# Scores of two 64-wide attention layers as three products of rounded halves, with the halves' lower parts on VectorE and the value copies on ScalarE

## The chip, the cores and the metric

One core of a Trainium2 chip runs the whole program. The metric is the device time of one execution in microseconds (us), and lower is better. The kernel before was timed three times: 2611.3, 2613.22 and 2613.49 us, median 2613.22.

## What is computed

Four graph layers are applied one after the other to 32 graphs of 256 nodes and 256 features, each followed by a residual sum and a layer norm:

- `l0` (called A in the kernel) and `l3` (called D): masked attention with 4 heads of width 64
- `l1` (G): attention of 4 heads of width 256 with tanh scores and a gate
- `l2` (S, stages `b_...`): attention of 8 heads of width 32 with a cosine cut

The change touches A and D alone. For each of them the reference computes

```python
q = split_heads(x @ Wq)
k = split_heads(x @ Wk)
v = split_heads(x @ Wv)
sim = jnp.einsum('bhid,bhjd->bhij', q, k) * scale
sim = jnp.where(adjacency_mask[:, None, :, :], sim, neg)
attn = jax.nn.softmax(sim, axis=-1)
out = jnp.einsum('bhij,bhjd->bhid', attn, v)
```

and then the output product with `Wo`. Everything is fp32, with 256 nodes, 4 heads and 64 features in a head.

## The kernel before

The four layers of a graph are cut into stages, and each engine has a list of them, written out in the tables `FILL`, `ORDER` and `DRAIN`. An entry `("d_q", 2)` in `ORDER` means: stage `q` of layer D, for the graph two behind the loop's counter. `FILL` starts the pipeline, a loop repeats `ORDER` for most of the graphs, and `DRAIN` empties it. An engine takes its stages strictly in the order of its list; semaphores (`Signal`, `wait_ge`) hold it until the operands are there. In one round of the loop TensorE works on A of one graph, G of the one before, and S and D of two graphs before that, so that the layers cover each other's latencies. The tables are static; nothing is reordered at run time except by those waits.

Most of the matmuls outside the attention scores run as three products of rounded halves. A value is copied with rounding to the type fp32r (the upper half), `dve_lower` (L637) subtracts that from the exact value in PSUM and writes the rest (the lower half), and `pe_product` issues upper times upper, upper times lower and lower times upper (L469, L470, L471) into one accumulation.

The scores of A and D were not done so. In stages `q` and `k` of `act_attention` ScalarE copies the PSUM bank of q (L590) and of k (L596) to plain fp32 tiles `qt`, `kt` of 128 partitions by 2 by 256: partitions 0 to 63 hold one head, 64 to 127 the next. VectorE copies v (stage `v`, L665). In `scores(g, pair)` TensorE issues, for each of two node tiles, one matmul per half of the partitions (L526): 64 rows, 128 columns, 256 moving columns, the two heads going to two banks. A pair has 4 such matmuls, and in the trace each fp32 matmul has 2 records.

After the scores come, in this order along the data: `mask` on VectorE (L642, two instructions a head, the row maximum taken along), `exps` on ScalarE (L601, two a head), `norm_p` on VectorE (L681 and L685, for two heads), `probs` on TensorE (L535, 4 transposes a head), copies of these by ScalarE (L611, heads 0 and 2) and by VectorE (L693, heads 1 and 3), `values` on TensorE (L546), and the output copy `o_copy` (L616, and L637 for its lower half).

In the table `ORDER` TensorE takes the stages around the scores as

```python
("g_ha_t", 1), ("d_x_t", 2), ("g_gate_x", 1), ("g_gate", 1), ("d_q", 2),
("d_k", 2), ("d_v", 2), ("d_scores_0", 2), ("d_scores_1", 2), ("a_q", 0), ("a_k", 0), ("d_probs_0", 2),
("d_probs_1", 2), ("a_v", 0), ("a_scores_0", 0), ("d_probs_2", 2), ("a_scores_1", 0), ("d_probs_3", 2),
```

and VectorE as

```python
("g_sum", 2), ("g_stats", 2), ("d_v", 3), ("d_mask_0", 3), ("d_mask_1", 3), ("d_mask_2", 3), ("d_mask_3", 3),
("d_norm_p_0", 3), ("g_norm_out", 2), ("d_norm_p_1", 3), ("a_v", 1), ("d_probs_1", 3), ("a_mask_0", 1),
("a_mask_1", 1), ("a_mask_2", 1), ("d_probs_3", 3), ("a_mask_3", 1), ("a_norm_p_0", 1), ("a_norm_p_1", 1),
```

Stage `d_x_t` turns the rows that `b_norm_out` (L392, VectorE) has just written.

## Time and profile before

| | |
|---|---|
| time, median of 3 | 2613.22 us |
| time of the profiled execution | 2608.1 us |
| its span, first to last instruction | 2606.3 us |
| TensorE (PE) busy | 97% of the span |
| VectorE (DVE) busy | 75% |
| ScalarE (ACT) busy | 53% |
| GpSimd (POOL) busy | 35% |
| mean granted TensorE clock | 0.989 of full speed |

The span is that of one profiled execution; the other 1.8 us of its 2608.1 us lie before the first and behind the last instruction. Matmuls are pipelined, and the ends of their records are modelled, so a busy TensorE may still lose time between two starts. For TensorE the distance from start to start says more than the busy time.

### The profile page before, as it was taken

What the parts mean: (1) busy time and instruction counts of PE and PEld (TensorE: products, weight loads), DVE (VectorE), ACT (ScalarE), POOL (GpSimd) and SP (SyncE); (2) the same over time, 40 slices, a digit from 0 to 9 for tenths busy, and PEclk for the clock granted to TensorE, in tenths of its full rate; (3) what the DMA queues carried; (4) which work ended last, traced back from release to release, by engine and by line L of the source; (5) the groups of instructions that cost most, each with busy time, mean ns of one, the idle gap of its engine ahead of it and who ended that gap; (6) DMA issues with size and microseconds to landing.
All of it is one profiled execution on the core that took longest, in us unless ns stands there. A gap on an engine that the chain in (4) does not pass through costs nothing.

```text
span 2606.3 us, 62634 instructions
## 1 busy us (share of the span) xinstructions
PE 2537.0 (97%) x21649; PEld 2259.9 (87%) x21649; DVE 1965.8 (75%) x6629; ACT 1389.6 (53%) x3893; POOL 918.4 (35%) x987
## 2 busy tenths in 40 slices
PE   8999999999999999999999999999999999999996
PEld 7888888898888898888898888898888898888885
DVE  3467777777777777777777777777777777877776
ACT  2355555645555655555655555655554555554653
POOL 2243333343333343323343323343323344323331
PEclk8999999999999999999999999999999999999998
DMA  5000000000000000000000000000000000000000
GB/s 147 5 9 17 14 16 2 15 15 15 13 15 2 15 15 15 15 13 2 15 15 15 15 13 2 15 15 15 15 13 2 15 15 15 15 13 3 16 6 9
DMA packets 61897, 40.37 MB, mean 15 GB/s; under 512 B 30480, under 2 KB 61456, under 8 KB 61840
## 3 DMA queue, kind: packets, MB, share of 16 engines
q1 hardware_dynamic: 61840, 39.62, 5.2%
q8 instruction: 34, 0.56, 0.1%
q14 instruction: 23, 0.19, 0.0%
HBM read 31.22 MB, written 8.39 MB: 15 GB/s over the span
## 4 chain that ended last, share of the span: by engine, by line
PE 84%; DVE 7%; ACT 5%; issue 2%; POOL 1%; DMA 0%; ACTq 0%; DVEq 0%; SPq 0%; POOLq 0%
PE bank L469 21%; PE bank L471 19%; PE bank L470 19%; PE bank L1438 4%; ACT arena L601 4%; PE bank L526 4%; PE bank L535 3%; PE bank L458 3%; PE bank L546 3%; PE bank L1428 3%; PE bank L1418 2%; PE bank L1449 2%; DVE b L1805 1%; DVE arena_r L637 1%; PE bank L958 1%
## 5 line engine op out<-in xcount | busy, mean ns | idle before, releaser
L400 POOL TENSOR_SCALAR l_ve<-l_mv 128x2 f32<-128x2 f32 x128 | 28.5, 223 | 1047.6 <-DVE l_mv L385 1045.4
L469 PE MATMUL bank<-arena_r 128*128 128x256 f32 x1024 | 308.3, 301 | 0.1
L471 PE MATMUL bank<-arena_r 128*128 128x256 f32 x1024 | 289.6, 283 | 0.0
L470 PE MATMUL bank<-arena_r 128*128 128x256 f32 x1024 | 289.1, 282 | 0.0
L1594 ACT ACTIVATE b<-b,s_sh 128x256 f32<-128x256 f32 x496 | 246.9, 502 | 36.4 <-DVE s_sh L642 36.4
L1869 POOL TENSOR_TENSOR arena_r<-a,arena_r 128x512 fp32r<-128x512 f32 x128 | 165.7, 1295 | 219.8 <-ACT arena_r L1530 217.6
L1864 POOL TENSOR_TENSOR arena_r<-a,arena_r 128x512 fp32r<-128x512 f32 x128 | 168.4, 1316 | 184.3 <-ACT arena_r L1536 181.9
L469 PEld LDWEIGHTS bank<-arena_r 128*128 128x128 f32 x1024 | 195.0, 190 | 39.9 <-issue 39.3
L1760 DVE SCALAR_TENSOR_TENSOR b<-bank,b 128x256 f32<-128x256 f32 x496 | 182.7, 419 | 36.6 <-ACT b L1594 24.7
L470 PEld LDWEIGHTS bank<-arena_r 128*128 128x128 f32 x1024 | 195.3, 191 | 0.0
L471 PEld LDWEIGHTS bank<-arena_r 128*128 128x128 f32 x1024 | 194.7, 190 | 0.0
L1509 ACT ACTIVATE arena_r<-bank,g_b_z 128x256 fp32r<-128x256 f32 x256 | 106.8, 471 | 150.4 <-PE bank L471 150.3
L642 DVE CUSTOM_DVE_ANT_0 b<-bank,s_add 128x256 f32<-128x256 f32 x496 | 177.8, 419 | 10.8 <-issue 5.6
L1673 DVE SCALAR_TENSOR_TENSOR arena_r<-bank,g_b_z,arena_r 128x256 fp32r<-128x256 f32 x256 | 111.5, 476 | 87.7 <-ACT arena_r L1509 87.4
L601 ACT ACTIVATE b<-b,l_sh 128x256 f32<-128x256 f32 x256 | 126.7, 497 | 89.0 <-DVE l_sh L642 88.9
L469 PE MATMUL bank<-arena_r,g_w_z_hi 128*128 128x256 f32 x512 | 149.9, 293 | 4.8 <-DVE arena_r L1673 1.2
L469 PE MATMUL bank<-g_w_a_hi,arena_r 128*128 128x256 f32 x512 | 153.1, 299 | 0.0
L1522 ACT ACTIVATE a<-bank,g_c 128x256 f32<-128x256 f32 x256 | 106.0, 466 | 76.3 <-PE bank L471 76.1
L470 PE MATMUL bank<-arena_r,g_w_z_hi 128*128 128x256 f32 x512 | 144.5, 282 | 0.0
L471 PE MATMUL bank<-arena_r,g_w_z_lo 128*128 128x256 f32 x512 | 144.1, 281 | 0.0
L471 PE MATMUL bank<-g_w_a_hi,arena_r 128*128 128x256 f32 x512 | 144.1, 281 | 0.0
L470 PE MATMUL bank<-g_w_a_lo,arena_r 128*128 128x256 f32 x512 | 144.0, 281 | 0.0
(300 smaller groups left out, 9014.2 us busy)
## 6 DMA issues: line engine op xcount, KB each, us to landing
x_t_in<-in_x_t SPq DMA_DIRECT2D x32, 256.0 KB, 2.9
x_in<-in_x SPq DMA_DIRECT2D x32, 256.0 KB, 3.0
out<-x SPq DMA_DIRECT2D x32, 256.0 KB, 2.1
adj_a<-in_adj SPq DMA_DIRECT2D x32, 64.0 KB, 2.8
adj_t_in<-in_adj_t SPq DMA_DIRECT2D x32, 64.0 KB, 2.1
adj_b<-in_adj SPq DMA_DIRECT2D x32, 64.0 KB, 1.8
a<-in_L_gnn_W SPq DMA_DIRECT2D x4, 256.0 KB, 3.4
arena<-in_L_gnn_attn SPq DMA_DIRECT2D x4, 256.0 KB, 5.0
```

Of the source, the lines that this page charges most:

```text
L469: pe.matmul(out, w[0], x[0], start=first, stop=False)
L470: pe.matmul(out, w[0], x[1], start=False, stop=False)
L471: return pe.matmul(out, w[1], x[0], start=False, stop=last)
L601: last = act.activation(L.e[:, h, it, :], L.e[:, h, it, :], ACT.Exp, bias=L.sh[:, h, it:it + 1], scale=-1.0, accum_out=L.sums[:, h, it:it ...
L642: return dve.tensor_tensor_reduce(out, scores, add, -scale, ceiling, ALU.add, ALU.min, lowest)
L1509: last = act.activation(G.zt[h % 2][0][:, dt, :], BA[0][:, dt * NODES:(dt + 1) * NODES], ACT.Identity, bias=G.b_z[:, dt, h:h + 1])
L1522: last = act.activation(G.th[:, h % 2, mt, :], BA[2][:, mt * NODES:(mt + 1) * NODES], ACT.Tanh, bias=G.c[:, mt, h:h + 1])
L1594: last = act.activation(R.e[h // QUAD][:, n, it, :], R.e[h // QUAD][:, n, it, :], ACT.Exp, bias=S.sh[:, it, h:h + 1], scale=-1.0, accum_ou ...
L1673: last = dve.scalar_tensor_tensor(G.zt[h % 2][1][:, dt, :], BA[0][:, dt * NODES:(dt + 1) * NODES], G.b_z[:, dt, h:h + 1], G.zt[h % 2][0][: ...
L1760: last = dve.scalar_tensor_tensor(R.e[h // QUAD][:, n, it, :], R.quad_banks[h // QUAD][n][:, it * NODES:(it + 1) * NODES], COS_MIN, R.e[h ...
L1864: pool.tensor_tensor(G.wh[h % 2][1], G.whf[:, h % 2, :, :], G.wh[h % 2][0].bitcast(F32), ALU.subtract).then_inc(G.wh_sb.sem, 1)
L1869: pool.tensor_tensor(G.am[h % 2][1], G.th[:, h % 2, :, :], G.am[h % 2][0].bitcast(F32), ALU.subtract).then_inc(G.a.sem, 1)
```

## The change

- `qt` and `kt` become pairs of fp32r tiles. ScalarE writes the upper half of q and of k; the new stages `q` and `k` on VectorE subtract it from the bank and write the lower half (`dve_lower`, L637). `q_sb` and `k_sb` now count two steps, and TensorE waits for the second.
- `scores` issues three products in place of one, still on 64 rows for each head: 12 matmuls a pair in place of 4.
- The copy of v moves from VectorE to ScalarE.
- The stage tables are written anew for every engine. Around the scores TensorE now takes `g_gate_x` before `d_x_t`, and `a_v` before `d_probs_0`. VectorE has `d_k` and `d_q` among the steps of G's gate, no `d_v`, `g_norm_out` before `d_norm_p_0`, and `a_k` and `a_q` in front of `d_norm_p_1`. ScalarE has `a_k` and `a_q` between `d_exps_2` and `d_exps_3`, and `d_o_copy` behind `a_probs_2` and `b_x_t`. `w_d`, the rounding of D's weights on GpSimd, comes first in `FILL` instead of during graph 1. The places at which the rounds of the loop are cut move too.

```diff
 ORDER "PE"
-        ("b_values_1", 2), ("g_ha_1_1", 1), ("b_out", 2), ("g_ha_2_1", 1), ("g_ha_2_0", 1), ("g_ha_3_1", 1),
-        ("g_ha_3_0", 1), ("g_hf", 1), ("g_ha_t", 1), ("d_x_t", 2), ("g_gate_x", 1), ("g_gate", 1), ("d_q", 2),
-        ("d_k", 2), ("d_v", 2), ("d_scores_0", 2), ("d_scores_1", 2), ("a_q", 0), ("a_k", 0), ("d_probs_0", 2),
-        ("d_probs_1", 2), ("a_v", 0), ("a_scores_0", 0), ("d_probs_2", 2), ("a_scores_1", 0), ("d_probs_3", 2),
-        ("b_x_t", 1), ("d_values_0", 2), ("d_values_1", 2), ("a_probs_0", 0), ("a_probs_1", 0), ("a_probs_2", 0),
+        ("g_ha_2_1", 1), ("b_out", 2), ("g_ha_3_1", 1), ("g_ha_2_0", 1), ("g_ha_3_0", 1), ("g_hf", 1), ("g_ha_t", 1),
+        ("g_gate_x", 1), ("d_x_t", 2), ("g_gate", 1), ("d_k", 2), ("d_q", 2), ("d_v", 2), ("d_scores_0", 2),
+        ("d_scores_1", 2), ("a_k", 0), ("a_q", 0), ("a_v", 0), ("d_probs_0", 2), ("d_probs_1", 2), ("a_scores_0", 0),
+        ("d_probs_2", 2), ("a_scores_1", 0), ("d_probs_3", 2), ("b_x_t", 1),
...
 ORDER "ACT"
+        ("g_ha_t", 2), ("d_x_t", 3), ("g_gate", 2), ("d_k", 3), ("d_q", 3), ("d_v", 3), ("d_exps_0", 3),
+        ("d_exps_1", 3), ("d_exps_2", 3), ("a_k", 1), ("a_q", 1), ("d_exps_3", 3), ("d_probs_0", 3), ("a_v", 1),
+        ("d_probs_2", 3), ("a_exps_0", 1), ("a_exps_1", 1), ("a_exps_2", 1), ("a_exps_3", 1), ("a_probs_0", 1),
+        ("a_probs_2", 1), ("b_x_t", 2), ("d_o_copy", 3), ("a_o_copy", 1), ("g_x_t", 1), ("g_z_0", 1), ("b_q", 2),
...
 ORDER "DVE"
+        ("b_stats", 3), ("a_x_t", 1), ("b_norm_out", 3), ("g_ha_t", 2), ("d_x_t", 3), ("g_gate", 2), ("g_diff", 2),
+        ("g_mix", 2), ("d_k", 3), ("g_sum", 2), ("d_q", 3), ("g_stats", 2), ("d_mask_0", 3), ("d_mask_1", 3),
+        ("d_mask_2", 3), ("d_mask_3", 3), ("g_norm_out", 2), ("d_norm_p_0", 3), ("a_k", 1), ("a_q", 1),
+        ("d_norm_p_1", 3), ("d_probs_1", 3), ("a_mask_0", 1), ("a_mask_1", 1), ("a_mask_2", 1), ("d_probs_3", 3),
+        ("a_mask_3", 1), ("a_norm_p_0", 1), ("a_norm_p_1", 1), ("a_probs_1", 1), ("a_probs_3", 1), ("d_o_copy", 3),
...
 FILL "POOL"
+        ("w_d", 0), ("a_bias", 0), ("b_keep", 0), ("b_mask", 0), ("a_mask", 0), ("g_adj", 0), ("a_rstd", 0),
...
-    L.q_sb = Signal(ctx, nc, f"{name}_q_sb")
-    L.k_sb = Signal(ctx, nc, f"{name}_k_sb")
+    L.q_sb = Signal(ctx, nc, f"{name}_q_sb", 2)
+    L.k_sb = Signal(ctx, nc, f"{name}_k_sb", 2)
...
     def scores(g, pair):
-        pe.wait_ge(L.q_sb.sem, L.q_sb.at(g))
-        pe.wait_ge(L.k_sb.sem, L.k_sb.at(g))
+        pe.wait_ge(L.q_sb.sem, L.q_sb.at(g, 2))
+        pe.wait_ge(L.k_sb.sem, L.k_sb.at(g, 2))
         if pair == 1:
             pe.wait_ge(L.v_sb.sem, L.v_sb.at(g))
         for it in range(T):
-            for half in range(2):
-                rows = slice(DHA * half, DHA * half + DHA)
-                last = pe.matmul(B[2 * pair + half][:, it * NODES:(it + 1) * NODES],
-                                 L.qt[rows, pair, it * P:(it + 1) * P], L.kt[rows, pair, :],
-                                 start=True, stop=True)
+            for n, (a, b) in enumerate(((0, 0), (0, 1), (1, 0))):
+                for half in range(2):
+                    rows = slice(DHA * half, DHA * half + DHA)
+                    last = pe.matmul(B[2 * pair + half][:, it * NODES:(it + 1) * NODES],
+                                     L.qt[a][rows, pair, it * P:(it + 1) * P], L.kt[b][rows, pair, :],
+                                     start=(n == 0), stop=(n == 2))
...
-        act.activation(L.qt[:, :, :], view(B[1]), ACT.Copy).then_inc(L.q_sb.sem, 1)
+        act.activation(L.qt[0], view(B[1]), ACT.Copy).then_inc(L.q_sb.sem, 1)
...
-        act.activation(L.kt[:, :, :], view(B[2]), ACT.Copy).then_inc(L.k_sb.sem, 1)
+        act.activation(L.kt[0], view(B[2]), ACT.Copy).then_inc(L.k_sb.sem, 1)
+
+    def v(g):
+        if later(g):
+            act.wait_ge(L.o_psum.sem, L.o_psum.all(g - 1))
+        act.wait_ge(L.v_psum.sem, L.v_psum.at(g))
+        act.activation(L.v[:, :, :], view(B[3]), ACT.Copy).then_inc(L.v_sb.sem, 1)
...
-    def v(g):
-        if later(g):
-            dve.wait_ge(L.o_psum.sem, L.o_psum.all(g - 1))
-        dve.wait_ge(L.v_psum.sem, L.v_psum.at(g))
-        dve.tensor_copy(L.v[:, :, :], view(B[3])).then_inc(L.v_sb.sem, 1)
+    def q(g):
+        dve.wait_ge(L.q_sb.sem, L.q_sb.at(g, 1))
+        dve_lower(dve, B[1], L.qt).then_inc(L.q_sb.sem, 1)
+
+    def k(g):
+        dve.wait_ge(L.k_sb.sem, L.k_sb.at(g, 1))
+        dve_lower(dve, B[2], L.kt).then_inc(L.k_sb.sem, 1)
...
-        A.e, A.pt, A.qt, A.kt, A.v, A.xb = plain(10, 4), plain(16, 4), plain(14), plain(15), plain(8), x1
+        A.e, A.pt, A.qt, A.kt, A.v, A.xb = plain(10, 4), plain(16, 4), (a32r(14), a32r(18)), (a32r(15), a32r(19)), plain(8), x1
...
-        D.e, D.pt, D.qt, D.kt, D.v, D.xb = b32(4, 4), b32(8, 4), b32(1), b32(2), b32(3), x3
+        D.e, D.pt, D.qt, D.kt, D.v, D.xb = b32(4, 4), b32(8, 4), (b32s(1), b32s(10)), (b32s(2), b32s(11)), b32(3), x3
```

## Rows read from the trace of the kernel before

**Rows 1.** The page: span and busy time of each engine.
```profile
span 2606.3 us, 62634 instructions
...
PE 2537.0 (97%) x21649; PEld 2259.9 (87%) x21649; DVE 1965.8 (75%) x6629; ACT 1389.6 (53%) x3893; POOL 918.4 (35%) x987
```

**Rows 2.** Windows: length, busy of PE, PEld, DVE, ACT, POOL, clock, DMA.
```profile
0.00:272.40 272.40, 248.78 (x1931) 226.11 (x1931) 160.96 (x488) 118.59 (x300) 91.47 (x103) 0.94 0.15 42
272.40:2377.50 2105.10, 2089.18 (x18047) 1860.35 (x18047) 1639.78 (x5566) 1157.54 (x3267) 764.29 (x813) 1.00 0.04 13
...
1052.30:1064.30 12.00, 11.90 (x97) 9.40 (x95) 11.56 (x54) 9.44 (x35) 0.00 (x0) 1.00 0.00 0
1064.30:1130.20 65.90, 65.45 (x574) 59.50 (x576) 49.08 (x154) 33.45 (x88) 28.18 (x30) 1.00 0.05 15
```

**Rows 3.** Timeline of TensorE around D's scores: start, length, instruction, count.
```profile
1050.71 0.28 PE L470 MATMUL bank<-arena_r,b_r 128*128 128x256 f32 x1
1050.83 0.28 PE L471 MATMUL bank<-arena_r,b_r 128*128 128x256 f32 x1
1051.04 2.15 PE L526 MATMUL bank<-b 64*128 64x256 f32 x16
1053.11 0.39 PE L469 MATMUL bank<-arena_r,l_wq_hi 128*128 128x256 f32 x1
1053.34 0.28 PE L470 MATMUL bank<-arena_r,l_wq_hi 128*128 128x256 f32 x1
...
1128.90 0.49 PE L526 MATMUL bank<-b 64*128 64x256 f32 x2
```

**Rows 4.** Timeline of TensorE around A's scores and transposes.
```profile
1058.51 1.14 PE L526 MATMUL bank<-arena 64*128 64x256 f32 x8
1059.57 0.66 PE L535 MATMUL bank<-ident,b 128*128 128x128 f32 x4
...
1064.30 0.94 PEld L535 LDWEIGHTS bank<-ident,arena 128*128 128x128 f32 x8 [0.56 <-DVE arena L685]
```

**Rows 5.** Whole trace, TensorE, by line and form: count, busy and mean ns.
```profile
L526 PE MATMUL bank<-arena 64*128 64x256 f32 x512 | 72.3, 401 | 0.0
```

**Rows 6.** Timeline before D's scores, and ScalarE's last exponential of D.
```profile
1042.67 0.60 PE L458 MATMUL bank<-ident,a 128*128 128x128 f32 x4
...
1043.30 0.42 PEld L458 LDWEIGHTS bank<-ident,x 128*128 128x128 f32 x4 [0.27 <-DVE x L392]
1043.31 0.60 ACT L1580 ACTIVATE arena_r<-bank 128x512 fp32r<-128x512 f32 x1 [1.20 <-PE bank L458]
1043.94 0.69 DVE L637 TENSOR_TENSOR arena_r<-bank,arena_r 128x512 fp32r<-128x512 f32 x1
1049.77 0.60 ACT L596 ACTIVATE b<-bank 128x512 f32<-128x512 f32 x1 [0.84 <-PE bank L471]
...
1056.59 0.49 ACT L601 ACTIVATE b<-b,l_sh 128x256 f32<-128x256 f32 x1
```

**Rows 7.** Timeline of VectorE from D's scores to A's masks.
```profile
1051.21 0.69 DVE L665 COPY b<-bank 128x512 f32<-128x512 f32 x1 [0.23 <-PE bank L471]
1052.31 0.42 DVE L642 CUSTOM_DVE_ANT_0 b<-bank,l_add 128x256 f32<-128x256 f32 x1 [0.41 <-PE bank L526]
...
1052.66 0.42 DVE L642 CUSTOM_DVE_ANT_0 b<-bank,l_add 128x256 f32<-128x256 f32 x1
...
1057.01 0.36 DVE L681 RECIPROCAL l_iv<-l_sums 128x2 f32<-128x2 f32 x2
...
1058.68 0.69 DVE L665 COPY arena<-bank 128x512 f32<-128x512 f32 x1 [0.28 <-PE bank L471]
...
1059.89 0.41 DVE L642 CUSTOM_DVE_ANT_0 arena<-bank,l_add 128x256 f32<-128x256 f32 x1
...
1061.45 0.43 DVE L642 CUSTOM_DVE_ANT_0 arena<-bank,l_add 128x256 f32<-128x256 f32 x1
```

**Rows 8.** TensorE's waits, whole trace: us in total, times, longest.
```profile
PE bank L535 <- DVE arena L685: 4.5, 27, 0.2
```

More of the change, by code:

```diff
@@ L118 @@
-        ("g_ha_3_1", 1), ("g_ha_3_0", 1), ("d_k", 0), ("d_q", 0), ("g_ha_t", 1), ("g_gate_x", 1), ("d_scores_0", 0),
-        ("g_gate", 1), ("d_v", 0), ("a_k", 2), ("a_q", 2), ("d_probs_0", 0), ("d_scores_1", 0), ("a_scores_0", 2),
-        ("d_probs_1", 0), ("a_v", 2), ("d_values_0", 0), ("a_scores_1", 2), ("a_probs_0", 2), ("d_probs_2", 0),
-        ("d_probs_3", 0), ("a_probs_1", 2), ("a_probs_2", 2), ("a_probs_3", 2), ("a_values_0", 2), ("a_values_1", 2),
-        ("d_values_1", 0), ("b_x_t", 1), ("a_out", 2), ("d_out", 0), ("b_q", 1), ("b_m", 1), ("g_x_t", 2), ("b_k", 1),
[7 rows of a table removed]
@@ L130 @@
-        ("g_gate_x", 2), ("g_gate", 2), ("d_q", 1), ("d_k", 1), ("d_v", 1), ("d_scores_0", 1), ("d_scores_1", 1),
[3 rows of a table removed]
-        ("a_out", 3),
[3 rows of a table added]
+        ("g_gate", 0), ("a_q", 1), ("a_k", 1), ("a_v", 1), ("a_scores_0", 1), ("b_x_t", 0), ("a_scores_1", 1),
[8 rows of a table added]
+        ("g_ha_1_1", 1), ("g_ha_3_0", 1), ("g_ha_3_1", 1), ("d_k", 0), ("g_ha_t", 1), ("g_gate_x", 1), ("d_q", 0),
+        ("g_gate", 1), ("d_v", 0), ("a_k", 2), ("a_q", 2), ("d_scores_0", 0), ("d_scores_1", 0), ("a_v", 2),
+        ("a_scores_0", 2), ("d_probs_0", 0), ("a_scores_1", 2), ("d_probs_1", 0), ("d_values_0", 0), ("a_probs_0", 2),
@@ new lines @@
+        ("d_probs_2", 0), ("a_probs_1", 2), ("d_probs_3", 0), ("a_probs_2", 2), ("a_probs_3", 2), ("a_values_0", 2),
+        ("a_values_1", 2), ("d_values_1", 0), ("b_x_t", 1), ("a_out", 2), ("d_out", 0), ("b_q", 1), ("b_m", 1),
+        ("g_x_t", 2), ("b_sem", 1), ("b_k", 1), ("g_z_0", 2), ("g_wh_0", 2), ("b_unit_t", 1), ("g_wh_1", 2),
[6 rows of a table added]
+        ("g_hf", 2), ("g_ha_t", 2), ("g_gate_x", 2), ("d_x_t", 1), ("g_gate", 2), ("d_k", 1), ("d_q", 1), ("d_v", 1),
+        ("d_scores_0", 1), ("d_scores_1", 1), ("a_k", 3), ("a_q", 3), ("a_v", 3), ("d_probs_0", 1), ("d_probs_1", 1),
@@ L156 @@
+        ("g_ha", 1), ("g_ha_t", 1), ("d_k", 0), ("d_q", 0), ("d_v", 0), ("g_gate", 1), ("a_k", 2), ("a_q", 2),
+        ("d_exps_0", 0), ("d_exps_1", 0), ("d_exps_2", 0), ("a_v", 2), ("d_exps_3", 0), ("a_exps_0", 2),
+        ("a_exps_1", 2), ("d_probs_0", 0), ("a_exps_2", 2), ("a_exps_3", 2), ("d_probs_2", 0), ("a_probs_0", 2),
+        ("a_probs_2", 2), ("a_o_copy", 2), ("d_o_copy", 0), ("b_x_t", 1), ("g_x_t", 2), ("g_z_0", 2), ("b_q", 1),
[5 rows of a table added]
     ],
     "DVE": [
[L158 removed]
```

178 lines of the change are left out of this document (89 added, 89 removed), and 232 rows, old and new, of tables (DRAIN, FILL, ORDER).

## The prediction

> **What bounds the kernel now.** I read the page first: TensorE is busy for 97% of the span, VectorE for 75% [rows 1]. That names the engine, but a busy share of pipelined matmuls hides small waits, so I went on to the windows. Before 272 us and after 2377 us PE is busy in 91% and 87% of the time; between them in 99% [rows 2]. The middle is regular: D's scores start at 1051.04 and again at 1128.90, so a graph takes 77.86 us [rows 3], and this length, repeated some 28 times, decides the time.
>
> The question is which parts of those 77.86 us are PE's own work and where it waits. The windows split a round at 1064.3 us. In the 12.0 us ahead of that, from D's masks to A's normalising, VectorE is busy for 11.56 us, 96%. In the other 65.9 us it is busy for 49.1 us, 75% [rows 2]. So there is one stretch in which VectorE is as full as PE. Its end shows in PE's waits: L535, the transposes of A's probabilities, waits for VectorE's L685 27 times, once in almost every round, 0.17 us each time [rows 8]; the timeline has it at 1064.30 [rows 4]. PE has no slack to give there. What it gains between D's scores and this point only makes it wait longer, unless VectorE gets there sooner too. A second small wait is in the other part: `d_x_t` starts at 1043.30, 0.27 us idle, on `b_norm_out` (L392) [rows 6]. The four transposes before it start 0.11 us apart from 1042.67 [rows 6], so the last at 1043.00 and the next could at 1043.11: it costs 0.19 us.
>
> **The scores on TensorE.** A pair of A is 4 fp32 matmuls, 8 records of 401 ns mean [rows 5], 3.2 us if they ran singly. It takes 1.06 us from its start to the next stage's (1058.51 to 1059.57) [rows 4], so the two halves of the rows run at the same time. D's two pairs together take 2.07 us (1051.04 to 1053.11) [rows 3].
>
> Now there are 12 fp32r matmuls in a pair. No row shows one on 64 rows. A full one of the same 256 columns starts 0.12 us after the one before it (1050.71, 1050.83), and the second after a change of tile shape 0.23 us after the first (1053.11, 1053.34); the first on a new shape comes 0.21 us behind the last of the old (1050.83 to 1051.04) [rows 3]. If the halves pair up as the fp32 ones do, a pair is six rounds: 0.23 + 4 x 0.12 + 0.21 to the next shape = 0.92 us, a gain of 0.14 us. D's two, side by side, are 0.23 + 10 x 0.12 + 0.21 = 1.64 us, a gain of 0.43 us. A graph gains 2 x 0.14 + 0.43 = 0.7 us of PE. If the halves don't pair up it is 12 x 0.12 = 1.44 us and more, 0.5 us lost for a pair. I take the first, since the fp32 rows show the halves side by side, and keep the second as a rival.
>
> In the row, weights are loaded for every record of full-width fp32r, and the starts still follow at 0.12 us [rows 3]. [...]
>
> **The lower halves on VectorE, the value copies on ScalarE.** `dve_lower` from a bank takes 0.69 us [rows 6], a copy of v 0.69 us, and two such operations in a row (`a_v` and `d_probs_1`) take from 1058.68 to 1059.89, 0.61 us each [rows 7]. Each layer gets two lower halves and loses one copy: +0.61 us of VectorE for A and for D, +1.2 us for a graph of 77.86. Outside the full stretch they are covered by its 25% of free time. ScalarE gets a copy of 0.60 us more a layer [rows 6]; at 53% [rows 1] it has room, except where it stands ahead of an exponential (below).
>
> **Leg 1: from A's probabilities round to D's scores.** This leg is PE's. `d_x_t` is moved behind `g_gate_x`, 1.4 us later, so its wait of 0.19 us goes. What is late next is D's own input. From the last transpose the chain is 0.31 us to ScalarE's copy, 0.63 us from there to VectorE (1043.31, 1043.94), and 0.75 us (0.69 and a semaphore) to PE [rows 6]: 1.69 us. PE has only `g_gate` in between, 12 x 0.12 us and 0.11 us more for its longer first step, 1.55 us: a new wait of 0.14 us at `d_k`. Then `d_scores_0`: behind the last record of `d_q` the same chain takes 0.38 + 0.63 + 0.75 = 1.76 us (ScalarE's k copy starts at 1049.77, 0.38 us behind the last record of that product, which by 12 records of v at 0.12 us before 1050.83 lies at 1049.39 [rows 3, 6]), and `d_v` covers 12 x 0.12 + 0.21 = 1.65 us: a wait of 0.11 to 0.15 us, where before there was none. Leg 1: -0.19 + 0.14 + 0.15 = +0.10 us. Queued behind `d_k` and `d_q` on VectorE are `g_sum` and `g_stats`; they end 0.1 to 0.3 us ahead of the first mask by the same durations, and `g_norm_out` follows the masks, so GpSimd has 3 us for its factor.
>
> **Leg 2: scores to masks.** The first mask starts 1.27 us after D's scores do (1051.04, 1052.31) [rows 3, 7]. The pair ends about 0.15 us sooner: -0.15 us.
>
> **Leg 3: VectorE's stretch.** From the first mask to PE's wait at 1064.30 it is 11.99 us [rows 4, 7]. `a_v` leaves and `a_k`, `a_q` come, all in front of A's masks: +0.61 us. Two idle times go with it. Before `a_v` VectorE waited for the product, 0.28 us in the row, 0.35 us by its usual overlap of starts. And A's third mask: four instructions at 0.345 us (1052.31, 1052.66) from 1059.89 end at 1061.27, but the next starts at 1061.45 [rows 7], 0.18 us lost on `a_scores_1`; with VectorE later and PE earlier that goes too. Leg 3: +0.61 - 0.35 - 0.18 = +0.08 us. ScalarE nearly binds in this leg: its exponentials are 0.49 us each, the last of D starts at 1056.59 [rows 6], and the two copies ahead of `d_exps_3` push its end to about 1058.05; VectorE came to `d_norm_p_1` at 1057.01, 4.70 us behind the first mask [rows 7], and comes 2 x 0.61 us later now, 5.92 us behind it, near 1058.2. The cover is 0.1 us, and whatever exceeds it adds to the leg.
>
> **Sum.** +0.10 - 0.15 + 0.08 = +0.03 us a graph, 1 us over 28 rounds. PE's 0.7 us a graph turns almost wholly into a longer wait at L535, some 0.8 us where 0.17 us stood. In the fill and drain the layers run alone, and there scores of A and D gain 0.15 to 0.4 us each and pay 0.1 to 0.7 us for the longer chain; `w_d` at the front of GpSimd's list takes its eight operations into a time in which GpSimd otherwise waits. I count -2 us for both, as two of the four layers of the first graphs are PE's. From the profiled execution's 2608.1 us that makes 2607 us. The median of the runs shown is 5.1 us above it, so 2612 us, with 2605 to 2620 for this case, whose steps are each good to about 0.1 us a graph.
>
> **Rivals.**
> The saved PE time shows. If VectorE comes through its stretch 0.4 to 0.7 us sooner than I count (more idle absorbed, `d_scores_1` without a wait for v earlier, so masks earlier), the round shrinks by up to PE's 0.7 us: 28 x 0.7 = 20 us, 2593 us; half of it gives 2603. For it: PE is 97% busy, and the only wait for VectorE in the round is 0.17 us. Against it: the 96% of VectorE in just that stretch, with work added to it.
>
> VectorE's stretch grows more than I count (slower). Its place is `a_k`/`a_q` ahead of `d_norm_p_1` with ScalarE's two copies ahead of `d_exps_3`. If none of the idle is absorbed, leg 3 is +0.61 us; with the cover of 0.1 us missed by 0.1 more, +0.7. Price 0.5 to 0.65 us a graph, 14 to 18 us: 2627 to 2631 us; half of it 2620. It decides from the point where `d_exps_3` ends later than 5.9 us behind D's first mask.
>
> The halves don't pair up in fp32r: 0.5 us more for each of four pairs. A's are partly covered by PE's waiting; D's first is on the path, as is what goes beyond 0.8 us in the stretch: 1.2 to 2 us a graph, 34 to 56 us, about 2655 us. That would also be the case in which the products don't run at the fp32r rate. Against it stand the fp32 rows.
>
> A new fill or drain that is better or worse by more than 6 us is possible, since all tables are written anew; no row prices that.
>
> **How the numbers follow.** My forecast 0.40, the saved PE time (whole or half) 0.29, the longer stretch 0.20, no pairing 0.06, fill or drain 0.05 (either side). A measurement of this kernel can tell about 0.2%, 5 us, from no change. Of my forecast's 0.40 some 0.05 falls below and 0.05 above that; from the rivals 0.28 and 0.23 lie outside, and 0.09 near. So faster 0.36, the same 0.36, slower 0.28. The range leaves out the case without pairing and the tails: 2593 to 2630 us.
>
> **What would show it.** PE records of L526: 1536 in each layer, in pairs, a pair of A in 0.9 us; 1.4 us would be no pairing. L535 on L685: longer waits, 0.6 to 1 us a round, if I am right; none if PE's gain shows. No wait on L392 before `d_x_t`. VectorE above 95% busy between D's masks and A's normalising. The round stays at 77.9 us. The prediction is wrong if the round is under 77.6 or over 78.2 us.

## The result, and the profile after

The changed kernel takes 2656.8 us, median of four runs (2653.8 to 2658.6), against 2613.4 us of the kernel before on the same chip (2611.3 to 2614.6): a ratio of 1.0173, interval 1.016 to 1.0185. It is slower by 43.5 us; forecast were 2612 us and a range up to 2630.

The page of the changed kernel, with its DMA queues:
```profile
span 2653.9 us, 63624 instructions
...
PE 2547.6 (96%) x22161; PEld 2276.2 (86%) x22161; DVE 2018.4 (76%) x6693; ACT 1430.2 (54%) x3957; POOL 926.1 (35%) x987
...
q14 instruction: 154, 1.25, 0.2%
q8 instruction: 35, 0.57, 0.1%
```
TensorE is busy for 11 us more than in [rows 1], the span is 48 us longer: most of what came is waiting. The last two lines are a place that I had not read before predicting. Queue 8 and queue 14 bring instructions. In the built program TensorE's part has 579,200 bytes, which fits the 0.57 MB of queue 8, and the parts of the other engines have some 0.2 MB, which fits what queue 14 moved before: 23 packets and 0.19 MB. Now queue 14 moves 154 packets and 1.25 MB.

TensorE's timeline around the scores, the counterpart of [rows 3, 4]:
```profile
1071.25 1.78 PE L530 MATMUL bank<-b_r 64*128 64x256 f32 x24
1072.96 0.39 PE L472 MATMUL bank<-arena_r,l_wk_hi 128*128 128x256 f32 x1
...
1078.37 0.97 PE L530 MATMUL bank<-arena_r 64*128 64x256 f32 x12
1079.27 0.66 PE L539 MATMUL bank<-ident,b 128*128 128x128 f32 x4
...
1084.30 1.18 PE L539 MATMUL bank<-ident,arena 128*128 128x128 f32 x8 [0.23 <-DVE arena L699]
...
1150.66 0.50 PE L530 MATMUL bank<-b_r 64*128 64x256 f32 x4
```
The scores do what was forecast: a pair of A takes 0.90 us (1078.37 to 1079.27) for 1.06 before, D's two take 1.71 for 2.07. From D's scores to A's probabilities it is 13.05 us, 0.21 less than the 13.26 of before (1051.04 to 1064.30). But the round is 79.41 us long instead of 77.86, so 1.8 us came outside that stretch.

The windows show it too, with the columns of [rows 2]; the first is VectorE's stretch, which is full, the second the rest of the round:
```profile
1072.40:1084.30 11.90, 11.56 (x109) 9.47 (x105) 11.90 (x55) 9.99 (x35) 2.31 (x4) 1.00 0.00 1
1084.30:1151.80 67.50, 66.20 (x581) 59.87 (x583) 50.70 (x155) 34.24 (x90) 26.12 (x27) 1.00 0.05 15
```

TensorE's waits, whole trace, the counterpart of [rows 8]:
```profile
PE bank L472 <- DVE arena_r L1703: 21.3, 26, 1.0
PE bank L539 <- DVE arena L699: 12.7, 55, 0.5
```
The second is the wait that I expected to grow. The first is new: L1703 is the lower half of G's attention result (`g_p_1`), which `g_p_2`'s product on TensorE reads. The timeline has it once in each round:
```profile
1126.25 0.09 DVE L654 DVE_READ_ACCUMULATOR2_ANT s_sh<- 128x1 f32 x1
...
1127.12 1.15 PE L1444 MATMUL bank<-b 32*128 32x256 f32 x16
...
1128.18 0.69 DVE L1703 SCALAR_TENSOR_TENSOR arena_r<-bank,arena_r 128x512 fp32r<-128x512 f32 x1 [1.84 <-issue]
...
1129.01 0.35 PE L472 MATMUL bank<-arena_r 128*128 128x256 f32 x1 [0.74 <-DVE arena_r L1703]
```
VectorE stands still for 1.84 us and waits for nothing that the profile shows ("issue"). VectorE's line above the gap is the end of `b_mask_7`, the one below is `g_p_1`: the last and the first stage of VectorE's loop body in the new tables. The DMA view of this one round (1071 to 1151 us) has five instruction packets; the same view of a round before has none:
```profile
q14 instruction: 5, 0.04, 0.2%
```
By the packets' own times in the trace, one of the five starts at 1126.26 us, 0.01 us behind VectorE's last operation ahead of the gap.

### The profile page after: what moved, and what is told of

Same layout as the page of the kernel before. It is cut to its first block, busy times and chain, and to the rows that moved or that the text cites. A ratio compares the mean times of both kernels' runs of the same rounds, so it can differ in the third digit from the quotient of the medians.

```text
span 2653.9 us, 63624 instructions
## 1 busy us (share of the span) xinstructions
PE 2547.6 (96%) x22161; PEld 2276.2 (86%) x22161; DVE 2018.4 (76%) x6693; ACT 1430.2 (54%) x3957; POOL 926.1 (35%) x987
## 3 DMA queue, kind: packets, MB, share of 16 engines
q14 instruction: 154, 1.25, 0.2%
## 4 chain that ended last, share of the span: by engine, by line
PE 79%; DVE 8%; issue 5%; ACT 5%; SPq 1%; POOL 1%; DMA 0%; DVEq 0%; POOLq 0%; ACTq 0%
PE bank L472 21%; PE bank L473 18%; PE bank L474 18%; PE bank L1454 4%; ACT arena L611 4%; PE bank L530 3%; PE bank L461 3%; PE bank L539 3%; PE bank L550 3%; PE bank L1465 2%; PE bank L1434 2%; DVE b L654 2%; PE bank L1444 1%; DVE arena_r L649 1%; ACT arena_r L1574 1%
## 5 line engine op out<-in xcount | busy, mean ns | idle before, releaser
L403 POOL TENSOR_SCALAR l_ve<-l_mv 128x2 f32<-128x2 f32 x128 | 36.6, 286 | 976.8 <-DVE l_mv L388 976.5
L1880 POOL TENSOR_TENSOR arena_r<-a,arena_r 128x512 fp32r<-128x512 f32 x128 | 165.2, 1290 | 307.1 <-ACT arena_r L1552 306.8
L1885 POOL TENSOR_TENSOR arena_r<-a,arena_r 128x512 fp32r<-128x512 f32 x128 | 177.1, 1384 | 216.5 <-ACT arena_r L1546 216.5
L1689 DVE SCALAR_TENSOR_TENSOR arena_r<-bank,g_b_z,arena_r 128x256 fp32r<-128x256 f32 x256 | 111.9, 478 | 89.1 <-ACT arena_r L1525 88.9
L472 PE MATMUL bank<-g_w_a_hi,arena_r 128*128 128x256 f32 x512 | 155.5, 304 | 0.0
L1703 DVE SCALAR_TENSOR_TENSOR arena_r<-bank,arena_r 128x512 fp32r<-128x512 f32 x128 | 87.7, 685 | 87.8 <-issue 50.1
L1679 DVE TENSOR_TENSOR a<-bank,g_b_wh 128x256 f32<-128x256 f32 x256 | 96.1, 417 | 73.9 <-PE bank L474 73.8
L649 DVE TENSOR_TENSOR arena_r<-bank,arena_r 128x512 fp32r<-128x512 f32 x160 | 107.3, 686 | 52.6 <-ACT arena_r L626 30.2
```

Of the source, the lines that this page charges most:

```text
L472: pe.matmul(out, w[0], x[0], start=first, stop=False)
L649: return dve.tensor_tensor(halves[1], view(bank), halves[0].bitcast(F32), ALU.subtract)
L1689: last = dve.scalar_tensor_tensor(G.zt[h % 2][1][:, dt, :], BA[0][:, dt * NODES:(dt + 1) * NODES], G.b_z[:, dt, h:h + 1], G.zt[h % 2][0][: ...
L1880: pool.tensor_tensor(G.wh[h % 2][1], G.whf[:, h % 2, :, :], G.wh[h % 2][0].bitcast(F32), ALU.subtract).then_inc(G.wh_sb.sem, 1)
L1885: pool.tensor_tensor(G.am[h % 2][1], G.th[:, h % 2, :, :], G.am[h % 2][0].bitcast(F32), ALU.subtract).then_inc(G.a.sem, 1)
```

## The experiments

Each ratio below is against the kernel before, run on the same chip in the same series. Two theories stood at the start. **A:** it is the place of VectorE's loop body (292 instructions) in its program that brings the packets and the gap: at the changed kernel's place instructions are fetched again in each round (five packets), at the place of before the body stays loaded, by which is meant that no instruction packet comes in the rounds. **B:** the gap belongs to the branch, or to the schedule at the new cut. The place was shifted by repeated waits on a count that is long reached, two of which make one instruction; "begins at" is the place of the loop body's first instruction in the built program of VectorE. The 64 instructions of the first run below make the page's count 63,688 instead of 63,624 and VectorE's part of the built program 111,360 bytes instead of 107,264, which is 64 bytes an instruction.

```diff
 dve.wait_ge(const_ready, 6)
+for _n in range(128):
+    dve.wait_ge(const_ready, 6)
```

**Changed kernel, 64 instructions ahead.**

> The changed kernel with 64 more instructions on VectorE ahead of all its work (128 repeated waits on a count that is reached already, two to an instruction), so that its loop body (292 instructions) begins at the 630th instead of the 566th instruction of its program; nothing else is altered. Theory A (where the body lies in the program decides whether it stays loaded): the instruction packets of 8192 B in each round (five) and VectorE's stall of 1.84 us at the start of g_p_1 vanish, PE's wait for g_p_1's lower half (1.0 us a round) goes down to under 0.1, and the time falls by 26 x 0.8 to 26 x 1.5 us, to 2615 to 2636 us. Theory B (the stall belongs to the branch of the loop, or to the place in the order at which the loop is cut): stall and packets stay, 2652 to 2660 us.

2628.6 us (2626.5 to 2631.7), ratio to before 1.0053 (1.0036 to 1.007). Nothing but the place of the code was altered, and 28 us are gone. The page's DMA queues have 23 packets on queue 14 again:
```profile
q14 instruction: 23, 0.19, 0.0%
```
None of them falls between 520 and 2370 us, where the changed kernel has 116 (0.95 MB): at 630 VectorE goes through its body round after round without an instruction packet, so the body stayed loaded there, and at 566 it did not. In the same steady part (520 to 2370 us) TensorE has one wait left:
```profile
PE bank L539 <- DVE arena L699: 10.9, 48, 0.2
```
The place in front of `g_p_1` was not without idle time there either. VectorE waits for ScalarE, and the next operation is a short one:
```profile
1040.99 0.69 DVE L1705 SCALAR_TENSOR_TENSOR arena_r<-bank,arena_r 128x512 fp32r<-128x512 f32 x1 [0.82 <-ACT arena_r L1556]
1041.60 0.68 DVE L1700 TENSOR_TENSOR a<-a,g_adj_t 128x512 f32<-128x512 f32 x1
```
So of the stop of 1.84 us some 1.0 us is new. It costs twice in the changed kernel. Set side by side, TensorE's starts in a round of the two kernels part by 0.86 us at `g_p_2`, and by another 0.28 us at `b_transpose_4` and `b_transpose_5`, which read VectorE's cut scores. These are late because the operation behind `g_p_1` (L1698, in the shifted kernel L1700) starts inside a running operation of GpSimd and takes 1.75 us:
```profile
1128.69 1.30 POOL L1880 TENSOR_TENSOR arena_r<-a,arena_r 128x512 fp32r<-128x512 f32 x1 [1.42 <-ACT arena_r L1552]
1128.79 1.75 DVE L1698 TENSOR_TENSOR a<-a,g_adj_t 128x512 f32<-128x512 f32 x1
```
In the changed kernel's trace 29 of the 128 operations of this line start inside one of GpSimd's `TENSOR_TENSOR` operations, and 28 of them take over 1 us; the other 99 take 0.66 to 0.75 us. In the shifted kernel it is 3 and 2. No run moved GpSimd's operation alone.

**Kernel before, 40 instructions ahead.**

> The kernel before with 40 more instructions on VectorE ahead of all its work, so that its loop body (295 instructions) begins at the 565th instead of the 525th instruction, about where the changed kernel's begins. Theory A: instruction packets appear in every round and VectorE stalls by 1.5 to 2.2 us behind its own loop's branch, between b_cut_2 and b_cut_3; PE waits for what follows there, so the time rises, by 26 x 0.3 to 26 x 1.5 us, to 2620 to 2652 us. Theory B: no packets, no stall, 2611 to 2616 us.

The packets came, 153 of them, but a longer time did not: 2614.3 us, ratio 1.0002 (0.9992 to 1.0011). The expectation of a loss was wrong; in the trace a round is 0.13 us longer (medians 78.00 and 77.87 us), which the total doesn't show. Its timeline at the cut, where `b_cut_3` follows `b_cut_2`:
```profile
628.12 0.08 DVE L1762 DVE_READ_ACCUMULATOR b<-bank,b 128x1 f32 x1
629.83 0.42 DVE L1762 SCALAR_TENSOR_TENSOR b<-bank,b 128x256 f32<-128x256 f32 x1 [1.63 <-ACT b L1594]
...
634.39 0.49 DVE L1675 SCALAR_TENSOR_TENSOR arena_r<-bank,g_b_z,arena_r 128x256 fp32r<-128x256 f32 x1 [1.38 <-ACT arena_r L1509]
```
The same two places in the unshifted kernel before:
```profile
628.32 0.42 DVE L1760 SCALAR_TENSOR_TENSOR b<-bank,b 128x256 f32<-128x256 f32 x1 [0.81 <-ACT b L1594]
...
630.69 0.69 DVE L1770 COPY b<-bank 128x512 f32<-128x512 f32 x1 [0.39 <-PE bank L1438]
...
633.73 0.48 DVE L1673 SCALAR_TENSOR_TENSOR arena_r<-bank,g_b_z,arena_r 128x256 fp32r<-128x256 f32 x1 [1.75 <-ACT arena_r L1509]
```
Half of the stop lies in 0.81 us in which VectorE waited for ScalarE anyway, and the rest is eaten by the idle times behind it: the 0.39 us ahead of the second copy are gone, and the last wait is 1.38 us instead of 1.75. The view names ScalarE as releaser of the 1.63 us, though its operation had ended 0.95 us before, so here the stop of the refetch stands under another name; one of the round's five packets starts at 627.78 us, 0.42 us ahead of the gap. The stop is nearly as long as in the changed kernel (1.63 and 1.84 us); what it costs depends on what stands behind the cut.

**Changed kernel, 128 instructions ahead.**

The loop above with `range(256)`.

> The changed kernel with 128 more instructions on VectorE ahead of all its work; its loop body begins at the 694th instruction. [...] If the grain is the 128 instructions of a packet of 8192 B, 128 more give the same position in a block as none: packets and stall stay, 2652 to 2660 us. Theory B: 2652 to 2660 us.

2655.7 us, ratio 1.0161 (1.0144 to 1.0178), 154 packets. DVE's gap and PE's wait (520 to 2370 us) are back:
```profile
PE bank L472 <- DVE arena_r L1705: 18.6, 23, 1.0
...
DVE arena_r L1705 <- issue: 44.1, 23, 2.1
```
So the effect repeats after 128 instructions, which is a packet: VectorE's part of the built program is 8192 bytes longer (115,456 for 107,264), and a packet of these rounds has 8192 bytes (five are 0.04 MB). Over all runs of this study, bodies of 288 to 295 instructions that begin at 519, 525, 527, 630 or 631 ran without packets in the rounds; those that begin at 565, 566 or 694 had five a round. That the place decides, as theory A has it, is shown; what makes one place better than another is not: counted in packets of 128 instructions, the body lies in three of them at 566 and 694 (refetched) and in four at 630 (not). Since all bodies are about as long, the runs can't tell either whether it is the place of the first or of the last instruction that counts.

**Only the cut moved.** VectorE's loop is cut behind `b_cut_2` as in the kernel before, its work in the same order:

```diff
 ORDER["DVE"]:
+  ("b_cut_3", 3), ("b_copy_1", 3), ... ("b_mask_7", 3),
   ("g_p_1", 2), ("g_a_3", 2), ... ("b_cut_2", 2),
-  ("b_cut_3", 2), ("b_copy_1", 2), ... ("b_mask_7", 2),
```

> The changed kernel with only VectorE's loop cut at another place: behind b_cut_2, as in the kernel before, instead of ahead of g_p_1 (the twelve stages between are moved from the end of the body to its start; the order in which VectorE does its work in the rounds is the same). 40 more instructions ahead put the body at instruction 566, exactly where the changed kernel's begins, so instruction packets in each round are expected to stay. Theory A (the refetch stalls VectorE by 1.8 us wherever the cut is, and costs only where TensorE waits for what follows): PE's wait for g_p_1's lower half of 1.0 us goes, the time falls to that of the shifted changed kernel, 2624 to 2634 us, with about 150 instruction packets. Rival (the packets cost their time anywhere, by contention or by the later VectorE): 2645 to 2660 us.

2666.0 us, ratio 1.0206 (1.0191 to 1.0221): worse than at `g_p_1`. Theory A's addition, that this place has slack, holds for the old order only. The gap has moved with the cut, in the timeline:
```profile
1041.54 0.42 DVE L1777 SCALAR_TENSOR_TENSOR b<-bank,b 128x256 f32<-128x256 f32 x1 [1.21 <-issue]
```
And TensorE's waits, 520 to 2370 us:
```profile
PE bank L1453 <- DVE b L1777: 15.0, 23, 0.9
...
PE bank L471 <- DVE arena_r L1704: 10.5, 23, 0.5
PE bank L1443 <- DVE s_sh L653: 6.4, 23, 0.3
```
In the new tables TensorE reads what stands behind the cut at once (the cut scores for a transpose, `g_p`'s lower half, the masks' sums for `b_cos_1`) and waits at three places, 1.4 us a round.

That settles 29 of the 43.5 us: the shifted kernel is 14.5 us behind the kernel before on its chip. The next runs are about these 14.5 us and about where the scores' saving went. In the middle part the trace gives the length of a round: 24 rounds lie between the scores of D for graph 4 and for graph 28.

| kernel | us | ratio (interval) | mean round, us | median round, us |
|---|---|---|---|---|
| before | 2613.4 | 1 | 77.88 | 77.87 |
| before, shifted 40 | 2614.3 | 1.0002 (0.9992, 1.0011) | 78.03 | 78.00 |
| changed | 2656.8 | 1.0173 (1.016, 1.0185) | 79.34 | 79.37 |
| changed, shifted 64 | 2628.6 | 1.0053 (1.0036, 1.007) | 78.26 | 78.25 |
| new tables, fp32 scores | 2626.3 | 1.0051 (1.0038, 1.0065) | 78.18 | 78.18 |
| old tables, value copies only | 2609.5 | 0.9997 (0.9988, 1.0006) | 77.95 | 77.93 |
| old tables, whole arithmetic | 2672.6 | 1.0237 (1.0223, 1.0252) | 79.74 | 79.67 |
| same, lower halves earlier | 2660.9 | 1.0189 (1.0176, 1.0203) | 79.44 | 79.37 |
| hybrid of the tables | 2631.9 | 1.0076 (1.0062, 1.0089) | 78.15 | 78.09 |
| hybrid, unshifted | 2626.8 | 1.006 (1.0046, 1.0073) | 78.05 | 78.00 |

The last of the 24 rounds already runs into the drain (79.46 us in the hybrid, 78.52 in the changed kernel), and the others of a kernel mostly repeat within 0.05 us, so the median says more. By the medians the refetch is 1.12 of the 1.50 us that a round has grown by, and 0.38 us are left.

**Value copies alone, old tables.**

```diff
 def act_attention(...):
+    def v(g):
+        ...
+        act.activation(L.v[:, :, :], view(B[3]), ACT.Copy).then_inc(L.v_sb.sem, 1)
 ORDER["ACT"]: ... ("d_k", 3), +("d_v", 3), ... ("d_probs_0", 3), +("a_v", 1), ...
 ORDER["DVE"]: -("d_v", 3), -("a_v", 1)
```

> The kernel before, with its own written orders, and of the change only the one part: the value copies of both 64-wide attention layers are ScalarE's, put into ScalarE's order behind the copies of queries and keys (of D) and behind D's first probability copy (of A). Scores stay fp32. VectorE's loop body begins at instruction 519 and lies as before's does, without packets in the rounds. Theory T (VectorE's stretch before A's normalising is what PE waits for, once in each round by 0.17 us): A's value copy, 0.6 us, leaves that stretch, the wait goes, and the time falls by up to 28 x 0.17 us: 2608 to 2613 us. Rival W (ScalarE gets its exps and its D probability copy later by the two copies, 0.6 us each, and PE waits there): 2615 to 2630 us.

2609.5 us, ratio 0.9997: no difference that can be told. The wait at L535 is the same 3.9 us in 24 rounds as before, so A's value copy on VectorE was not what set it. There are two reasons. The wait that the list counts isn't where the prediction and the theory put it, at the end of VectorE's stretch. In the kernel before it stands 1.34 us behind that, at A's third set of transposes (`a_probs_2`), which follows VectorE's second normalising directly; at the first set TensorE is idle for 0.10 us, which the list leaves out:
```profile
1064.30 1.18 PE L535 MATMUL bank<-ident,arena 128*128 128x128 f32 x8
1065.64 1.07 PE L535 MATMUL bank<-ident,arena 128*128 128x128 f32 x7 [0.16 <-DVE arena L685]
```
And the freed time of VectorE turned into a wait for A's scores on TensorE, at A's first mask:
```profile
988.23 0.42 DVE L650 CUSTOM_DVE_ANT_0 arena<-bank,l_add 128x256 f32<-128x256 f32 x1 [0.79 <-PE bank L526]
```
A's probabilities start 13.27 us behind D's scores, as before. So in the old tables the stretch is not set by VectorE alone.

**New tables without the halves.** The code of the run before (fp32 scores, value copies on ScalarE) with the changed kernel's tables:

```diff
 ORDER["DVE"]: -("d_k", 3), -("d_q", 3), -("a_k", 1), -("a_q", 1)
```

> The new orders without the halves: the changed kernel's written orders, value copies on ScalarE, but fp32 scores and no lower halves of queries and keys on VectorE (their four stages left out of its order). 72 more instructions ahead on VectorE keep its body clear of packets (it begins at 630). Beside the shifted changed kernel (2628.6 us) it tells what the halves are worth on these orders. Theory T (new orders cost the time, and a faster TensorE in the scores gives nearly all of its 0.7 us back as waits for VectorE): about the same, 2620 to 2634 us. Theory W (VectorE's lower halves cost the time): faster than the shifted changed kernel by 10 us or more, 2605 to 2618 us.

2626.3 us beside 2628.6 with the halves: in the same tables, rounded halves gain nothing. TensorE's 0.7 us a graph is spent elsewhere, as forecast. The list has 0.18 us a round at A's transposes here:
```profile
PE bank L535 <- DVE arena L688: 4.3, 24, 0.2
```
That is the third set alone. With TensorE's idle time at the first set it is 0.28 us a round here (0.10 and 0.18), and 0.45 with the halves (0.24 and 0.22).

**Whole arithmetic in the old tables.**

```diff
 ORDER["DVE"]: ... ("g_sum", 2), +("d_q", 3), ("g_stats", 2), -("d_v", 3), +("d_k", 3), ...
               ("g_norm_out", 2), +("a_k", 1), +("a_q", 1), ("d_norm_p_1", 3), -("a_v", 1), ...
```

> The whole arithmetic of the change (three products of rounded halves, lower halves on VectorE, value copies on ScalarE) in the written orders of the kernel before, with the new stages put in where the values' copies or their neighbours stood, and its loop cut where before's is. 104 more instructions ahead on VectorE keep its body (295 instructions, from the 631st) clear of packets in the rounds. Theory T (the 14 us by which the shifted changed kernel is still behind come from its new orders: new waits of about 0.27 us at g_z_3 and 0.15 us at g_p_1, with no part of the arithmetic in them): 2608 to 2618 us. Theory W (they come from the arithmetic itself, by VectorE's four more half-microsecond pieces and ScalarE's copies): 2622 to 2635 us.

2672.6 us, neither theory's number. D's scores wait for the last lower half, which stood behind `g_stats`:
```profile
1083.01 1.22 PE L530 MATMUL bank<-b_r 64*128 64x256 f32 x16 [1.07 <-DVE b_r L649]
```

**Lower halves earlier.**

```diff
 ORDER["DVE"]:
-  ("g_sum", 2), ("d_q", 3), ("g_stats", 2), ("d_k", 3), ...
-  ("g_norm_out", 2), ("a_k", 1), ("a_q", 1), ("d_norm_p_1", 3)
+  ("d_q", 3), ("g_sum", 2), ("d_k", 3), ("g_stats", 2), ...
+  ("a_k", 1), ("a_q", 1), ("g_norm_out", 2), ("d_norm_p_1", 3)
```

> The whole arithmetic of the change in the written orders of the kernel before, as in the run that gave 2672.6 us, with only the places of the four lower halves changed: D's ahead of and behind g_sum (they were ahead of and behind g_stats), A's ahead of g_norm_out (they were behind it). VectorE's body is kept clear of packets. Theory P (in that run TensorE's waits of 1.14 us ahead of D's scores and 0.6 us ahead of A's came from the place of these pieces alone): both waits go down to under 0.3 us, the round to 77.7 to 78.0 us and the time to 2607 to 2620 us. Rival W (the old orders have no room for the arithmetic): it stays over 2640 us.

2660.9 us. D's wait fell to 0.2 us, A's stayed at 0.5, so its place on VectorE was not its cause. VectorE itself was idle ahead of it, and ScalarE's timeline shows why:
```profile
1001.39 0.49 ACT L611 ACTIVATE b<-b,l_sh 128x256 f32<-128x256 f32 x1
...
1001.88 0.58 ACT L600 ACTIVATE arena_r<-bank 128x512 fp32r<-128x512 f32 x1
1002.36 0.58 ACT L594 ACTIVATE arena_r<-bank 128x512 fp32r<-128x512 f32 x1
...
1002.49 0.69 DVE L649 TENSOR_TENSOR arena_r<-bank,arena_r 128x512 fp32r<-128x512 f32 x1 [1.25 <-ACT arena_r L600]
...
1003.84 0.39 PE L530 MATMUL bank<-arena_r 64*128 64x256 f32 x2 [0.45 <-DVE arena_r L649]
```
The upper halves of A's keys and queries stand behind all eight exponentials of D. The lower halves add a step to this chain, which the old place seems to have no room for; the hybrid below moves it, but other stages with it. In the shifted changed kernel the copies come ahead of the last two exponentials, and TensorE's wait is under 0.1 us there:
```profile
990.01 0.58 ACT L600 ACTIVATE arena_r<-bank 128x512 fp32r<-128x512 f32 x1
990.49 0.58 ACT L594 ACTIVATE arena_r<-bank 128x512 fp32r<-128x512 f32 x1
990.96 0.50 ACT L611 ACTIVATE b<-b,l_sh 128x256 f32<-128x256 f32 x1
```

**Hybrid.** From `g_gate` to A's values the new tables, everything else (G, B, the cuts of the loops) from the old ones; on ScalarE:

```diff
 ORDER["ACT"]:
-  ("d_q", 3), ("d_k", 3), ("d_exps_0", 3), ..., ("d_exps_3", 3), ("a_k", 1), ("a_q", 1), ("d_probs_0", 3),
+  ("d_k", 3), ("d_q", 3), ("d_v", 3), ("d_exps_0", 3), ..., ("a_k", 1), ("a_q", 1), ("d_exps_3", 3), ("d_probs_0", 3), ("a_v", 1),
```

> The whole arithmetic of the change, with the changed kernel's written orders for the two attention layers' stretch (from g_gate to A's values; ScalarE copies A's keys and queries ahead of D's last two exps, VectorE makes the lower halves where the changed kernel does) and the orders of the kernel before for the rest of the round (layers G and B), with the loops cut where before's are; VectorE's body is kept clear of packets. Theory T (of the 14 us by which the shifted changed kernel is behind, all but fill and drain come from its new orders in G and B, +0.6 us a round; the attention stretch by itself gives -0.2 and two waits of some 0.1 us): the round is 77.7 to 78.0 us, the time 2606 to 2616 us, the value that the prediction gave for the change as a whole. Rival: the stretch costs more when G and B follow in the old order, 2622 to 2632 us as the shifted changed kernel.

The round is 78.15 us (median 78.09), not 77.7 to 78.0; the total of 2631.9 us also carries a fill and drain written for this trial (graph 4's scores start 10.7 us later than in the kernel before), so the round is what counts. Set side by side with the round of before, by the starts of TensorE's stages: A's probabilities come 0.22 us earlier, `g_z_1` 0.06 earlier (0.11 is given back to a wait), `d_k` 0.05 earlier, `d_v` 0.03 later, the next D scores 0.24 later. The stages from `b_scores_0` to `g_hf` have before's lengths, each within 0.01 us. In the shifted changed kernel the same part, from D's output to `d_v`, is 59.04 us against 58.58 before and 58.78 in the hybrid: the new order of G and B is 0.26 us longer than the old one in this part. The clearest place is `g_z_3`, whose product starts 0.31 us behind the last of four transposes (0.03 us in the kernel before and in the hybrid); VectorE's L1691 had ended 0.15 us before. The waits left in the hybrid (520 to 2370 us) are:
```profile
PE bank L539 <- DVE arena L699: 10.9, 48, 0.2
PE bank L472 <- DVE arena_r L1691: 5.9, 24, 0.3
```

**Hybrid, unshifted.**

> The first run of these without the 104 instructions ahead of VectorE's work: its loop body begins at instruction 527 (295 instructions), two behind where before's begins. Theory A: no packets in the rounds and the same time as with them, within 3 us; the instructions put ahead cost nothing by themselves. Rival: two instructions more than before's start are enough to bring the packets back; then 150 packets, and a time between that run and 25 us more.

23 packets, round 78.05 us (median 78.00), 2626.8 us. The total is 5.1 us below the hybrid's, more than the 3 us expected, though the intervals of the two ratios overlap. Packets come or stay away by the place of the body. The round is 0.09 us shorter than with the instructions ahead, and all of it lies at `g_z_1`, where TensorE's wait for VectorE's L1691 (here L1689) is all but gone:
```profile
PE bank L472 <- DVE arena_r L1689: 0.8, 5, 0.2
```
So the 0.11 us there belong to the shift and not to the tables; how a shift without packets makes them is open. Without them the attention stretch of the new tables costs 0.13 us a round (78.00 against 77.87).

**The last of VectorE's stretch.** Three runs move `g_norm_out` (0.73 us) out of it, and `b_x_t`, which reads its result, behind A's values. In the hybrid `g_norm_out` stood behind `d_mask_3`; it goes behind `d_o_copy`, and `b_x_t` behind `d_out` on TensorE. In the other two:

```diff
 ORDER["DVE"]:
-  ("g_norm_out", 2), ("d_norm_p_1", 3) ... ("a_probs_1", 1),
+  ("d_norm_p_1", 3) ... ("a_probs_1", 1), ("g_norm_out", 2),
```

In the kernel before:

> The kernel before with only this last move (g_norm_out behind a_probs_1, b_x_t behind A's values); no part of the change. It tells what the move gives without the rounded halves. Theory S: before waits less in this stretch (481 and 437 ns at two places, 0.42 us over the bare 310 and 190), so the move gives less, 0.2 to 0.4 us a round: 2599 to 2608 us. Rival: no change, 2608 to 2614 us.

On the old tables with the lower halves earlier:

> As the run above, and VectorE's normalising of G's output (g_norm_out, 0.75 us) taken out of VectorE's stretch ahead of A's normalising to behind a_probs_1, with the transposes and copies of its result (b_x_t) moved behind A's values on TensorE, ScalarE and VectorE. Theory S (VectorE's stretch is what takes the saving of the scores back): TensorE's waits ahead of D's second values and of A's probabilities, together some 0.8 us over the bare times, shrink by 0.4 to 0.7 us, and the time is 10 to 20 us below that of the run above, 2590 to 2608 us. Rival (what is moved is late for b_m, or the stretch is bound by ScalarE's exps): no gain, within 5 us of the run above.

On the hybrid:

> The run above with g_norm_out (0.73 us of VectorE) moved out of the stretch ahead of A's normalising to behind d_o_copy, and b_x_t behind d_out on TensorE and behind a_o_copy on the others. In the shifted changed kernel VectorE has no idle time from D's first mask to A's last normalising (12.7 us), where the kernel before has 0.55 us. Theory S (there VectorE's own work is the bound): A's probabilities start 0.3 to 0.6 us earlier against D's scores, and if what is moved is hidden the time is 5 to 15 us below the run above. Rival (ScalarE's exps come out as the bound at once, or b_m waits for b_x_t): no gain, or up to 20 us more, as the same move gave in the kernel before.

2632.2 us (1.0073, 1.0059 to 1.0086), 2665.8 (1.0208, 1.0194 to 1.0222) and 2656.5 (1.0168, 1.0154 to 1.0182): slower by 20, 5 and 25 us than without the move, so theory S missed all three. The median rounds are 78.54, 79.43 and 79.03 us. In the kernel before the 0.73 us turn into a wait for D's exponential, and A's probabilities start 13.27 us behind D's scores as they did:
```profile
987.97 0.17 DVE L681 RECIPROCAL l_iv<-l_sums 128x2 f32<-128x2 f32 x1 [0.69 <-ACT b L601]
```
In the hybrid they start 0.13 us earlier. The reading that fits both: the first half of the stretch is ScalarE's (eight exponentials of 0.49 us and, in the hybrid, two copies from the first mask on), and from `d_probs_1`'s copy to A's probabilities nothing changes (5.0 us in the kernel before, 4.8 in the hybrid, each with the move and without). Work taken out of the first half of VectorE's list gives next to nothing, and what was moved costs TensorE elsewhere: in the hybrid `b_m` starts 0.86 us behind the product ahead of it (0.12 us is the usual distance).

## Why the prediction was wrong

**The step that failed** is the sum itself, which leaves the round outside the attention layers as it is and says of the rewritten tables only that fill or drain may differ, since "all tables are written anew; no row prices that". With the tables moved the place of VectorE's loop body, the place of its cut and the order of G and B, all costed at nothing. Of the 1.50 us a round (medians 77.87 to 79.37), 1.12 is the refetch at the new cut (changed against shifted), which no step of the sum has. It is 29 of the 43.5 us, and shown by shifting the code alone. I read no queue of instruction packets before predicting, though the diff changes every engine's list and the profile has the queue.

**The scores on TensorE: right.** 0.90 and 1.71 us for 0.92 and 1.64; the halves pair up. TensorE loads weights for each product, 22161 loads for 22161 products on the page, and still twelve products take 0.90 us, where twelve starts 0.12 us apart would be 1.44. The sign "1536 in each layer" was a slip: 24 records a graph make 768 in each, and the trace has 768 and 768.

**Where PE waits: misread.** The prediction saw the end of VectorE's stretch in the 27 waits of 0.17 us at L535 and placed them at 1064.30. They lie 1.34 us later, between A's two normalisings. At 1064.30 TensorE is idle for 0.10 us, so the stretch was closer to balanced than the prediction had it: in the old tables VectorE waits there for TensorE's scores as soon as a copy is taken from it.

**Leg 2: right. Leg 3: off by 0.15 us.** D's scores to the first mask took 0.16 us less (0.15 forecast), the stretch from there to A's probabilities 0.07 less (0.08 more forecast). Together it is 0.22 us a round by the means (13.26 to 13.04), where 0.07 was forecast. VectorE's window is 11.90 us full of 11.90; its 0.44 us of idle time is gone. I called the stretch VectorE's; the moved `g_norm_out` speaks for ScalarE in its first half. That most of TensorE's saving turns into waiting held: the halves are worth nothing in the same tables (ratios 1.0053 and 1.0051). Of the 0.7 us, 0.22 shows in the earlier start, 0.27 is taken at D's second values and 0.13 at A's first transposes. The wait that the prediction expected to grow from 0.17 to some 0.8 us is 0.45 for both sets of transposes, 0.27 before.

**Leg 1: sign right, size off.** +0.10 us was forecast. By the medians it is +0.35 us in the unshifted hybrid, which has the old order of G and B. The wait ahead of `d_x_t` is gone (0.19 forecast, 0.25 with its slower second transpose). In its place `d_k` starts 0.36 us behind the product ahead of it instead of 0.12, a wait of 0.24 us (0.14 forecast), and its own second product is 0.08 us late. D's scores wait 0.21 us (0.15 forecast), and A's third transposes 0.05 us more, which was not seen. So the chain from the bank over ScalarE and VectorE to TensorE was priced too low at both places.

**The sum of these** is +0.13 us a round instead of +0.03, some 3 us more: that alone would have been inside the range. The legs come to within 0.1 us of the sum partly by luck, since their errors cancel: leg 1 was priced 0.25 us too low, the stretch 0.15 us too high. What the shifted changed kernel has beyond it, 0.25 us a round or some 6 to 7 us, goes with the new order of G and B. What is left of the 14.5 us, about 5, lies in fill and drain, where I had counted -2 us; no run shows that term. The profiled executions have graph 4's scores 9.7 us later (505.9 to 515.6) and the end behind graph 28's scores 3 to 5 us longer (231.2, 234.1 and 235.9 us), which is more than the medians leave room for. But the profiled execution of the kernel before is 5 us below its median, and two kernels that differ only in the shift are 3.6 us apart at graph 4, so it isn't settled more closely. Which stages of the fill lose it was not tried.

**The rivals.** None of them was the case. TensorE's saving showed only in part (0.22 us) and was given back before the round's end, the stretch didn't grow, the halves paired up, and fill and drain account for some 5 us that the runs can't place. The chances also don't add up as written: with 0.28 and 0.23 outside and 0.09 near, "the same" gets 0.39 and "faster" 0.33, not 0.36 each.
